# Tiles of consecutive queries for the row maxima, and 32 by 32 transposes ahead of their placement

## The diff under test

A query tile becomes 128 consecutive queries, so that the maximum of query `t * 128 + p` is at partition `p`, column `t`. The three parts, 16 columns each, stand side by side in one 128x64 tile (the last 16 columns are zero). VectorE transposes that tile in 32 by 32 blocks (`flip`, in step 11 of a head), and 12 transfers of 16 runs of 64 B, three parts by four blocks of partitions, place the rows; before, it was 3 transfers of 128 runs of 32 B.

```diff
-        PLACES = 3
+        PLACES = 12
-        max_parts = [sb(f"max_parts{s}", [128, 3, KT], BF16) for s in range(2)]
+        max_parts = [sb(f"max_parts{s}", [128, 64], BF16) for s in range(2)]
+        max_rows = [sb(f"max_rows{s}", [128, 64], BF16) for s in range(2)]
             def place_max(h):
-                sp.wait_ge(split_step, (h.n + 1) * SPLITS)
+                sp.wait_ge(flipped, h.n + 1)
                 for part in range(3):
-                    row = q_rows[h.slot][KS + part:KS + part + 1, :].rearrange("a (p t) -> a p t", t=KT)
-                    sp.dma_start(row, max_parts[h.slot % 2][:, part, :]).then_inc(max_in_place[h.slot], 16)
+                    row = q_rows[h.slot][KS + part:KS + part + 1, :].rearrange("a (t b i) -> a t b i", b=4, i=32)
+                    for b in range(4):
+                        at = b * 32 + part % 2 * KT
+                        sp.dma_start(row[:, :, b, :], max_rows[h.slot % 2][at:at + KT, part // 2 * 32:part // 2 * 32 + 32]
+                                     ).then_inc(max_in_place[h.slot], 16)
             def split_max(h):
-                    pool.wait_ge(max_in_place[h.ahead(-2).slot], 16 * PLACES * h.ahead(-2).fills)
-                parts = [max_parts[h.slot % 2][:, n, :] for n in range(3)]
+                    pool.wait_ge(flipped, h.n - 1)
+                parts = [max_parts[h.slot % 2][:, n * KT:(n + 1) * KT] for n in range(3)]
             def two_for_max(h, t, m):
-                nc.tensor.matmul(pair[0], q[0:KX_ALL, t:SEQ:KT], k[0:KX_ALL, 2 * m * 512:(2 * m + 1) * 512],
+                nc.tensor.matmul(pair[0], q[0:KX_ALL, t * 128:(t + 1) * 128], k[0:KX_ALL, 2 * m * 512:(2 * m + 1) * 512],
-                nc.tensor.matmul(pair[1], low[64:64 + KX_ALL, t:SEQ:KT],
+                nc.tensor.matmul(pair[1], low[64:64 + KX_ALL, t * 128:(t + 1) * 128],
         # VectorE
+            def flip(h):
+                dve.wait_ge(split_step, (h.n + 1) * SPLITS)
+                if h.at_least(2):
+                    dve.wait_ge(max_in_place[h.ahead(-2).slot], 16 * PLACES * h.ahead(-2).fills)
+                nc.vector.transpose(max_rows[h.slot % 2][:], max_parts[h.slot % 2][:]).then_inc(flipped, 1)
                     take_off_again(1, n)
...
+            flip(Head(0, 0))
             maxima(late_pairs())
                     if j == KT - AHEAD - 1 and after:
                         join_tiles(h.ahead(1))
+                    if j == KT - AHEAD + 1 and after:
+                        flip(h.ahead(1))
```

More of the change, by code:

```diff
@@ L593, in attention_layer @@
         split_step = sem("split_step")
+        flipped = sem("flipped")
         scored = sem("scored")
@@ L830, in _ @@
             nc.gpsimd.memset(zero[:], 0.0).then_inc(v_filled, 1)
-            pool.wait_ge(v_filled, 9)
+            for s in range(2):
+                nc.gpsimd.memset(max_parts[s][:, 3 * KT:], 0.0).then_inc(v_filled, 1)
+            pool.wait_ge(v_filled, 11)
             def fetch_v(h):
```

## The program it belongs to

```python
q = (x @ Wq).reshape(B, S, H, Dh); k = ...; v = ...
scores = jnp.einsum('bihd,bjhd->bhij', q, k) * SCALE      # layer 1: + alibi bias
attn = jax.nn.softmax(scores, axis=-1)                    # subtracts each row's maximum
out = jnp.einsum('bhij,bjhd->bihd', attn, v)
```

## Where the time went without the edit

| | |
|---|---|
| time, median of 3 runs | 4289.63 us (4286.66 to 4291.7) |
| the profiled execution: its time, its span | 4289.68 us, 4287.9 us |
| mean granted TensorE clock | 0.96 |
| busy, share of the span: TensorE matmul, weight load | 93%, 44% |
| busy, share of the span: VectorE, ScalarE, GpSimd | 75%, 64%, 10% |
| stretch 600 to 1400 us, 800 us in the first attention layer, busy: | |
| TensorE matmul, weight load | 793.8 us, 254.9 us |
| VectorE, ScalarE, GpSimd | 735.7 us, 680.6 us, 52.4 us |
| mean of a maxima reduction, alone / back to back (731.6 us of 621) | 1220 ns / 1178 ns |
| idle of VectorE before it, ended by the maxima's matmuls | 46.8 us |
| idle of the maxima's weight loads, ended by VectorE | 51.2 us |
| SyncE's queue, waits for the sums to be copied out | 294.7 us, 20 times |

### One profiled run, no edit

The page is one execution under the profiler, slowest core; times in us unless marked ns, Lnnn a source line. Parts: engine busy times, 40 slices in busy tenths (PEclk is TensorE's granted clock), DMA queues, the critical chain, the costliest instruction groups (busy, mean ns, idle before and its releaser), DMA issues. The chain is left out here.

```text
span 4287.9 us, 88209 instructions
## 1 busy us (share of the span) xinstructions
PE 4004.0 (93%) x34676; PEld 1875.5 (44%) x34676; DVE 3229.7 (75%) x4027; ACT 2736.0 (64%) x5283; POOL 430.2 (10%) x793
## 2 busy tenths in 40 slices
PE   7799999999999976999999679999999999997898
PEld 5323333333333345788888432333333333333565
DVE  6889999999999835222222488999999999993998
ACT  4478888888888840333333336888888888885111
POOL 4000000000000000111111420000000000000000
PEclk9899999999999985999999788999999999999999
DMA  3311111111111021555555331111111111101000
GB/s 109 107 52 39 40 34 44 34 40 40 34 43 34 20 71 37 207 197 200 190 208 185 105 121 57 43 35 46 37 41 42 36 46 36 43 23 53 10 13 16
DMA packets 171179, 296.65 MB, mean 69 GB/s; under 512 B 74467, under 2 KB 126646, under 8 KB 165334
## 3 DMA queue, kind: packets, MB, share of 16 engines
q1 hardware_dynamic: 155668, 154.92, 12.1%
q0 software_dynamic: 14720, 136.33, 8.9%
q10 hardware_dynamic: 450, 0.63, 0.0%
HBM read 238.66 MB, written 52.30 MB: 68 GB/s over the span
## 5 line engine op out<-in xcount | busy, mean ns | idle before, releaser
L1138 DVE TENSOR_REDUCE B_tile_max<-B_ps_max 128x1 f32<-128x1024 f32 x1024 | 1205.4, 1219 | 120.1 <-PE B_ps_max L938 93.6
L1138 DVE TENSOR_REDUCE A_tile_max<-A_ps_max 128x1 f32<-128x1024 f32 x1024 | 1205.4, 1219 | 111.4 <-PE A_ps_max L938 84.8
L1116 ACT ACTIVATE B_probs<-B_ps_s 128x512 f32<-128x512 f32 x2048 | 1110.2, 596 | 200.6 <-PE B_ps_s L956 178.6
L1116 ACT ACTIVATE A_probs<-A_ps_s 128x512 f32<-128x512 f32 x2048 | 1110.2, 596 | 199.9 <-PE A_ps_s L956 177.8
L956 PE MATMUL B_ps_s<-B_q_rows,B_k_rows 105*32 105x512 bf16 x8192 | 628.8, 382 | 10.2 <-ACT B_probs L1116 10.2
L956 PE MATMUL A_ps_s<-A_q_rows,A_k_rows 99*32 99x512 bf16 x8192 | 628.3, 382 | 10.3 <-ACT A_probs L1116 10.3
L970 PE MATMUL B_ps_o<-B_probs,B_v_ones 128*32 128x512 f32 x4096 | 533.0, 595 | 10.3 <-ACT B_out_t L1122 7.4
L970 PE MATMUL A_ps_o<-A_probs,A_v_ones 128*32 128x512 f32 x4096 | 533.0, 595 | 10.3 <-ACT A_out_t L1122 7.1
L1784 DVE SCALAR_TENSOR_TENSOR Me_prod<-Me_ps_h,Me_wts,Me_gated 128x256 f32<-128x256 f32 (+3 forms) x301 | 130.7, 438 | 523.4 <-ACT Me_gated L1754 505.4
L936 PE MATMUL B_ps_max<-B_k_rows,B_q_rows 54*128 54x512 bf16 x1024 | 398.0, 434 | 30.9 <-DVE B_tile_max L1138 27.6
L936 PE MATMUL A_ps_max<-A_k_rows,A_q_rows 48*128 48x512 bf16 x1024 | 398.7, 435 | 22.9 <-DVE A_tile_max L1138 22.9
(11 more groups left out here) (343 smaller groups left out, 3396.1 us busy)
## 6 DMA issues: line engine op xcount, KB each, us to landing
A_q_rows<-A_parts_q SPq DMA_DIRECT2D x128, 64.0 KB
A_spread<-A_all_inv SPq DMA_DIRECT2D x128, 64.0 KB, 2.0
B_q_rows<-B_parts_q SPq DMA_DIRECT2D x128, 64.0 KB
B_spread<-B_all_inv SPq DMA_DIRECT2D x128, 64.0 KB, 2.0
A_k_rows<-A_parts_k SPq DMA_DIRECT2D x63, 128.0 KB
B_k_rows<-B_parts_k SPq DMA_DIRECT2D x63, 128.0 KB
M_slot_out<-Me_outs SPq DMA_DIRECT2D x28, 256.0 KB
A_parts_q<-A_low_half SPq DMA_DIRECT2D x24, 256.0 KB, 2.5
```

The costliest lines, as they stand in the source:

```text
L1116: nc.scalar.activation(probs[:, n % PROBS, :], ps_s[bank_turn(h, n) % 3][:], ACT.Exp, scale=scale).then_inc(exp_done, 1)
L1138: nc.vector.tensor_reduce(tile_max[:, h.slot % 2, n // QB, n % QB // MW:n % QB // MW + 1], ps_max[p % 2][:].rearrange("p a n -> p (a n)"), ...
```

## Timing with the edit

New time over old: 0.9889, so faster.

The changed kernel took 4242.16 us, median of 4 runs (4239.73 to 4244.33), against 4289.81 us before: the ratio is 0.9889, with a 95% interval of 0.9872 to 0.9907. That is 48 us or 1.1% faster. The prediction was 4,294 us, within 4,212 to 4,320, with no change as the likeliest case.

A forecast was written before the change was run, and what follows sets the result against it. TensorE was taken to set the pace, with VectorE close behind. Terms of 0 us for the weight load, 3 for the transpose and 2 for the layers' head starts summed to 5 us slower: 4,294 us, range 4,212 to 4,320.

The forecast's parts named there:

- no change: Whole kernel: time stays within 0.2% of before, chance 0.42; faster by over 0.2% had 0.28, slower 0.30.
- TensorE sets the pace, VectorE close behind: Both attention layers: TensorE's matmuls cover 794 of 800 us, VectorE's work 736; VectorE's reductions bound any gain at some 200 us.
- The strided load costs no more than a contiguous one: Weight load of the maxima's matmuls: strided bf16 128 columns 141 ns, contiguous 128 columns 143 ns, so next to nothing gained.
- Only 0.07 us of a load is exposed: Between pairs of maxima matmuls: 0.28 us pass against 0.21 for 512 columns, leaving only 0.07 us of load exposed.
- If it did load faster: 0.04 us a pair, 80 us, 4,210 us: Maxima's weight loads: if consecutive bf16 columns loaded faster, some 0.04 us of each of 2,048 pairs would return.
- The added transpose and transfers: Per head: one 0.15 us VectorE transpose, costing TensorE say 3 us in all; twelve transfers issued in 5.1 us, 3 us to spare.
- the strongest case for slower: Placing of maxima: at 0.82 us a transfer it takes 9.8 us, and 62 heads each start 1.6 us late, 4,390 us.

## Afterwards

### Why the prediction was wrong

The main cause of the gain: with consecutive queries the maxima's weight load of 128 bf16 columns takes 93 ns in place of 141. With the consecutive queries alone, in one of the two layers, that layer's loop over the heads fell from 1322.3 to 1301.6 us, as with the whole change (1301.8). With the transpose and the twelve transfers alone it took 1321.7. The two loops are 41 of the 49 us that came off the profiled execution. The measured 4242 us lies inside the range of 4,212 to 4,320 only because the range reached down to a case that was held unlikely; the forecast itself was no change, for the reason that follows.

- **TensorE sets the pace, VectorE close behind.** Right, but not complete. With VectorE's reductions halved in the second layer its loop fell by 38.5 us, to 1283.8, so it does wait on VectorE. With shorter loads on top it fell no further (1283.8 and 1284.1 us), while TensorE's waits for ScalarE grew: a third limit stands just behind.
- **The strided load costs no more than a contiguous one.** This is the step that failed. The prediction set the strided load of 128 bf16 columns (141 ns) beside a contiguous load of 128 f32 columns (143 ns) and read them as one price. But the two types don't load alike: f32 columns lie 4 bytes apart, and bf16 columns taken 4 bytes apart loaded in 93 ns. Nor was 143 ns the one price of a contiguous f32 load: it belonged to transposes, and products in the same trace loaded 128 adjacent f32 columns in 190 ns:

```profile
L984 PEld LDWEIGHTS A_ps_max<-A_low_half,A_k_rows 128*128 128x128 f32 x64 | 12.2, 190 | 1.7
```

The second support was that the 32-column bf16 load, 95 ns, fits the same price for a column. It doesn't: that is 3.0 ns a column, and 141 ns for 128 is 1.1. Only a straight line with a fixed part passes through both, and any two loads lie on such a line. The contiguous 128-column bf16 load takes 93 ns, like the 32-column one. No row of the kernel before had a contiguous load of 128 bf16 columns, so the comparison that was needed didn't exist, and a chance of 0.42 on no change was too much.
- **Only 0.07 us of a load is exposed.** Wrong: it was read from one distance, that between the first and the second pair. The distance from the second pair to the scores was 0.37 us, 0.16 above the 0.21 us that was reckoned for 512 columns, and the gain came there: 0.042 us a step, as much as the step gained in all. The load shows there only while the second pair waits for VectorE: with the reductions halved that distance was 0.32 us with a load of 146 ns and with one of 93.
- **If it did load faster: 0.04 us a pair, 80 us, 4,210 us.** The mechanism was the right one, the load's own size was near (0.048 us), and what came back was half. Of 0.096 us a step, 0.042 stayed: most of one pair's part went into the wait for VectorE (only 0.342 to 0.334 us from pair to pair), and 0.007 us went to a longer wait for ScalarE. That makes 20.6 and 20.5 us in the two loops, of 48 us in all.
- **The added transpose and transfers.** The transpose takes 0.235 us, estimated 0.15; the issue of twelve transfers 7.5 us, expected 5.1. Both were underestimated and neither matters in the loop: the transfers began some 3 us earlier within a head than reckoned, and SyncE's queue was idle for 6 us behind them. The late start of each head, the strongest case for slower (4,390 us, above the top of the stated range), did not come.
- **What no term had: TensorE's clock ahead of the second loop.** Some 10 us of the gain in the profiled execution lie between the first layer's last scores and the second layer's first. Of these, 7.1 lie between the second layer's first reduction and its first scores (88.1 us before, 81.0 after), and they are VectorE's waits for TensorE (15.7 and 8.4 us), which are long where TensorE's granted clock had fallen to its lower level. In one such place before, 16 matmuls took 6.35 us at a granted clock of 0.58, after an idle time of 5.25 us; the same 16 took 3.72 us at 1.00 in the kernel with the transpose and the twelve transfers alone.
- **Not settled.** Whether the change or chance decides where the clock falls. With the consecutive queries alone the stretch between the layers was 5.2 us shorter than before, with the transpose and the twelve transfers alone in the second layer 9.1; these are single traces and the two don't add up. The timed ratios can't resolve it. The other 3 us of that stretch weren't traced to a cause.

In the two loops the clock played no part: the granted clock was 1.00 there before and after.

### What to carry to other kernels

A weight load is priced by a load of the same type, the same number of columns and the same distance between them; if the profile has none, the price is an open question and gets its own chance, not a zero. When a load shortens, look at the distances on both sides of every matmul that uses it, and at who will be waited for next: here the waits for VectorE and ScalarE took back more than half. Consecutive bf16 weights were worth a rearrangement off the loop's critical path here, even at 12 transfers for 3.

### What the runs showed of the hardware

- The time of a 128-column bf16 weight load against the distance of its columns: 93 ns at 2 and at 4 bytes, 110 at 8, 141 at 16 and at 32.
- A contiguous load of 128 bf16 columns (93 ns) takes no longer than one of 32 (95 ns, in a quarter of the array's columns). The Trainium skill, "TensorE: Matmul & The Clock Gate", section "LDWEIGHTS (loading the stationary operand)", prices a load by its columns alone, P / 1.2; for 128 that gives an estimate of 107 ns. The traces have 93 and 141 ns for the same 128 columns, so here the columns alone don't set the price.
- A transfer of 16 runs of 64 B takes as long to issue (0.59 us, median of 384 in the second layer) as one of 128 runs of 32 B (0.60, median of 96): the number of transfers counts, not that of their runs. The 7.53 us for twelve and 2.45 for three shown above are single groups.
- The same 16 matmuls (128x128 by 128x256, f32) took 3.72 us at a granted clock of 1.00 and 6.35 us at 0.58.
